# Six early maxima pairs at six points, and row loads of two parts each, in an attention and local-transformer kernel on eight cores

### Which function is being tuned?

```python
def reference(x, ...):                       # x: 1 x 4096 x 256
    xn = layernorm(x)
    return x + attn(xn) + ffn(xn)

def attn(x):                                 # 16 heads of 16, all 4096 x 4096 scores
    q, k, v = heads(x @ ((sigmoid(qkv_mask) > .5) * qkv_w).T)
    p = softmax(q @ k.T * 256 ** -0.5)       # row maxima are taken off before exp
    return (p @ v) @ ((sigmoid(out_mask) > .5) * out_w).T + gated_bias

def ffn(x):                                  # two layers, 8 heads of 64
    for l in range(2):                       # local attention over windows of 128
        x = x + local_attention(l2norm and rotary of shift_token(x) @ wqkv[l]) @ wo[l]
        x = x + gated_mlp(layernorm(shift_token(x)))
    return x
```

### Which lines change?

`EARLY` goes from 3 to 6, and each of the six early pairs gets a point of its own in the last chunk, in TensorE's and VectorE's programs alike; phase 0 then has 58 pairs, two in each of its first 29 slots, where it had 61 (three in three of the slots). The rows for the maxima are loaded with 32 rows (two parts) to a transfer in place of 16, which halves the number of transfers for `k_max` and `q_max`. In the fifth chunk the query rows of group 0 are loaded ahead of the keys, and those of group 1 only after the last keys.

```diff
@@ -210,7 +210,7 @@
     return STEPS_AT[(NC - 1) * PLACES + s]
 
 
-EARLY = 3
+EARLY = 6
 
 
 def spread_over(first, stop, total=MAXP):
@@ -276,8 +276,7 @@
 
 def early_parts(c, place):
 
-    n = EARLY // PLACES
-    return range(n * place, n * place + n) if c == NC - 1 else []
+    return [place] if c == NC - 1 else []
 
 
 def max_part(hg, i):
@@ -494,16 +493,18 @@
             def load_k_max(hg, hp, chunks, done):
                 cols = slice(chunks.start * CQ, chunks.stop * CQ)
                 for rg in range(2):
-                    for r, part in enumerate(K_MAX):
-                        at, row = 64 * rg + HD * r, (hg * HG + hp + 2 * rg) * HD
-                        sp.dma_start(k_max[at:at + HD, hp, cols], k_parts[part, row:row + HD, cols]).then_inc(done, 16)
+                    row = (hg * HG + hp + 2 * rg) * HD
+                    for at in range(64 * rg, 64 * rg + MROWS, 2 * HD):
+                        sp.dma_start(k_max[at:at + 2 * HD, hp, cols], k_parts[0:2, row:row + HD, cols]).then_inc(done, 16)
 
             def load_q_max(hg):
                 for hp in range(2):
                     for rg in range(2):
-                        for r, part in enumerate(Q_MAX):
-                            at, row = 64 * rg + HD * r, (hg * HG + hp + 2 * rg) * HD
-                            sp.dma_start(q_max[at:at + HD, hg % 2, hp, :], q_parts[part, row:row + HD, :]).then_inc(d_qm[hg % 2], 16)
+                        row = (hg * HG + hp + 2 * rg) * HD
+                        for part in range(2):
+                            at = 64 * rg + 2 * HD * part
+                            twice = q_parts[part:part + 1, row:row + HD, :].to_broadcast([2, HD, CQ])
+                            sp.dma_start(q_max[at:at + 2 * HD, hg % 2, hp, :], twice).then_inc(d_qm[hg % 2], 16)
 
             def load_q(hg):
                 rows = slice(hg * HG * HD, (hg + 1) * HG * HD)
@@ -538,14 +539,14 @@
                 if c == NC // 2:
                     for b in range(SPARE):
                         sp.wait_ge(d_parts[b], 16 * stored(split_of[c, False, 0], b))
+                    load_q_max(0)
                     for hp in range(2):
                         load_k_max(0, hp, range(0, NC // 2), d_km_half[0])
-                    load_q_max(0)
-                    load_q_max(1)
             for b in range(SPARE):
                 sp.wait_ge(d_parts[b], 16 * stored(len(SPLITS), b))
             for hp in range(2):
                 load_k_max(0, hp, range(NC // 2, NC), d_km_half[1])
+            load_q_max(1)
             sp.wait_ge(t_xT, NC)
             load_q(0)
             load_q(1)
@@ -757,11 +758,11 @@
                         after(pe, v_o, hg - 1)
                 if i % (MAXP // 2) == 0:
                     if hg == 0:
-                        pe.wait_ge(d_km_half[i // 32], 16 * 16)
+                        pe.wait_ge(d_km_half[i // 32], 8 * 16)
                     else:
-                        pe.wait_ge(d_km[i // 32], 8 * 16 * hg)
+                        pe.wait_ge(d_km[i // 32], 4 * 16 * hg)
                 if i == 0:
-                    pe.wait_ge(d_qm[hg % 2], 16 * 16 * (hg // 2 + 1))
+                    pe.wait_ge(d_qm[hg % 2], 8 * 16 * (hg // 2 + 1))
                 for rg in range(2):
                     r = slice(64 * rg, 64 * rg + MROWS)
                     ins = mm(ps[:, bank + rg, :], q_max[r, hg % 2, hp, w * P:w * P + P], k_max[r, hp, ch * CQ:ch * CQ + CQ],
@@ -1045,18 +1046,21 @@
                 first, second, third = (steps_in_chunk(c, place) for place in range(PLACES))
                 split_product(split_of[c, False, 0])
                 take(first, [0, 1])
+                early_maxima(c, 0)
                 chunk_values(c, 0)
                 take(first, [2, 3])
-                early_maxima(c, 0)
+                early_maxima(c, 1)
                 if c + 1 < NC:
                     chunk_transposed(c + 1)
                 take(second, [0, 1])
+                early_maxima(c, 2)
                 split_product(split_of[c, False, 1])
-                early_maxima(c, 1)
+                early_maxima(c, 3)
                 take(second, [2, 3])
+                early_maxima(c, 4)
                 chunk_values(c, 1)
                 take(third, [0, 1])
-                early_maxima(c, 2)
+                early_maxima(c, 5)
                 if c == 1:
                     split_product(split_of[c, True, 0])
                     split_product(split_of[c, True, 1])
```

### Where does the old version spend its time?

How to read it: one execution, slowest core, us unless ns; L and a number is a source line. 1 busy time by engine, 2 the same in 40 slices (tenths; PEclk the granted TensorE clock), 3 DMA queues, 4 the chain that set the end, 5 groups by cost and what they waited for, 6 DMA issues and landing times.

```text
span 846.5 us, 10967 instructions; the slowest of 8 cores (843.0 to 846.5 us)
## 1 busy us (share of the span) xinstructions
PE 736.0 (87%) x3882; PEld 311.7 (37%) x3882; DVE 510.7 (60%) x846; ACT 479.1 (57%) x986; POOL 155.3 (18%) x172
## 2 busy tenths in 40 slices
PE   4897978785969898999879888899998999999987
PEld 2464545432435322333423223233333332233433
DVE  6665758878954668775464776658866553311201
ACT  1654633231535547776553565587765556898672
POOL 3012253023220024110002031242120020511000
PEclk9989989896898999999989999999999999999989
DMA  7787577302140302455413030670320202220000
GB/s 206 202 217 190 138 220 151 71 1 43 19 64 1 43 8 40 105 85 97 76 67 83 1 63 7 97 124 31 51 41 10 38 2 42 59 51 1 1 0 26
DMA packets 37085, 58.60 MB, mean 69 GB/s; under 512 B 6375, under 2 KB 25191, under 8 KB 35747
## 3 DMA queue, kind: packets, MB, share of 16 engines
q1 hardware_dynamic: 31798, 43.87, 26.3%
q0 software_dynamic: 2064, 10.88, 4.6%
q10 hardware_dynamic: 3168, 3.15, 1.5%
HBM read 46.03 MB, written 11.80 MB: 68 GB/s over the span
## 4 chain that ended last, share of the span: by engine, by line
PE 62%; DVE 17%; ACT 10%; issue 7%; POOL 2%; DMA 1%; SPq 0%; ACTq 0%; DVEq 0%; POOLq 0%
PE ps L803 13%; PE ps L791 11%; DVE maxima L1429 9%; PE ps L767 7%; PE ps L957 7%; PE ps L855 6%; ACT arena L1151 5%; PE ps L970 4%; PE ps L925 2%; PE ps L892 2%; PE ps L916 2%; DMA k_stage<-in_x 1%; PE ps L904 1%; PE ps L1032 1%; PE ps L888 1%
## 5 line engine op out<-in xcount | busy, mean ns | idle before, releaser
L1429 DVE TENSOR_REDUCE maxima<-ps 128x2 f32<-128x1024 f32 x256 | 311.2, 1222 | 142.2 <-PE ps L767 141.4
L1151 ACT ACTIVATE arena<-ps 128x512 f32<-128x512 f32 x512 | 276.3, 599 | 161.4 <-PE ps L791 159.9
L791 PE MATMUL ps<-q_stage,k_stage 99*128 99x512 bf16 x512 | 163.0, 392 | 19.1 <-ACT arena L1151 12.2
L803 PE MATMUL ps<-arena,v_stage 128*32 128x512 f32 x1024 | 139.7, 619 | 0.0
L767 PE MATMUL ps<-k_max,q_max 64*128 64x512 bf16 x512 | 102.7, 400 | 38.5 <-DVE maxima L1429 31.5
L791 PEld LDWEIGHTS ps<-q_stage,k_stage 99*128 99x128 bf16 x512 | 35.5, 97 | 173.5 <-ACT arena L1151 97.9
L855 PE MATMUL ps<-wqkv,xT 128*128 128x512 f32 x148 | 72.9, 617 | 7.9 <-ACT kT L1127 4.6
L767 PEld LDWEIGHTS ps<-k_max,q_max 64*128 64x128 bf16 x512 | 24.7, 94 | 130.5 <-DVE maxima L1429 86.9
L671 POOL TENSOR_TENSOR arena<-arena,tab 128x256 f32<-128x256 f32 x48 | 34.3, 743 | 207.3 <-issue 178.7
L705 POOL TENSOR_TENSOR e_sb<-e_sb,rsum 128x512 f32<-128x512 f32 x38 | 39.4, 1038 | 162.5 <-DVE rsum L1521 162.5
L957 PE MATMUL ps<-e_sb,w 128*128 128x256 f32 (+3 forms) x240 | 59.1, 388 | 2.7 <-ACT e_sb L1207 2.7
(11 more groups left out here) (149 smaller groups left out, 742.1 us busy)
## 6 DMA issues: line engine op xcount, KB each, us to landing
k_stage<-k_parts SPq DMA_DIRECT2D x96, 128.0 KB, 5.2
k_parts<-k_stage SPq DMA_DIRECT2D x16, 384.0 KB, 5.7
k_max<-k_parts SPq DMA_DIRECT2D x48, 128.0 KB, 6.0
v_in<-v_tiles SPq DMA_DIRECT2D x16, 256.0 KB, 6.1
k_stage<-in_x ACTq DMA_DIRECT2D x6, 512.0 KB, 7.1
wqkv<-in_wqkv POOLq DMA_DIRECT2D x2, 1536.0 KB, 12.5
w<-in_w POOLq DMA_DIRECT2D x2, 1364.0 KB, 10.2
v_tiles<-v_in SPq DMA_DIRECT2D x4, 512.0 KB, 7.4
```

The source lines that it names most:

```text
L791: mm(ps[:, score_bank(hg, jt, h), :], k_stage[0:KALL, k % RING, h, at:at + P], q_stage[0:KALL, hg % 2, h, :], start=True, stop=True).then_ ...
L803: ins = mm(ps[VE * h:VE * h + VE, ACC, :], v_stage[:, k % 2, jt % KQT, VE * h:VE * h + VE], probs[:, e % PROBS, :], start=(jt == 0), stop= ...
L1151: nc.scalar.activation(probs[:, e % PROBS, :], ps[:, score_bank(hg, jt, h), :], ACT.Exp).then_inc(a_exp, 1)
L1429: v.tensor_reduce(maxima[:].rearrange("p (r x) c -> p r x c", r=2)[:, :, hp * QW + w, ch:ch + 1], ps[:, bank:bank + 2, :], AX.X, ALU.max). ...
```

### How long did it take before?

| | us |
|---|---|
| median of 3 runs | 849.67 (849.15 to 851.56) |
| profiled execution, time / span of its slowest core | 848.26 / 846.5 |
| TensorE matmuls busy | 736.0 (87%) |
| VectorE busy | 510.7 (60%) |
| ScalarE busy | 479.1 (57%) |
| first early maxima matmul / last `q_stage<-m_parts` load of phase 0 begins | 108.90 / 238.37 |

### What was expected?

It took VectorE and TensorE to set the pace by turns in phase 0, and a dependency in the last chunk; +3.6 - 3.0 - 0.3 - 0.8 = -0.5 us gave 849.2 us, range 845.5 to 852.5.

### What happened to the run time?

The kernel now needs 8.1% more time.

The kernel with the change took 918.6 us, against 849.8 us before: a ratio of 1.081 (95% interval 1.076 to 1.086), 69 us slower. The forecast was 849.2 us. Times are medians of all runs, and a ratio compares only runs in which neither half of the chip ran at a lower clock, so a ratio can differ a little from that of the two medians.

The account below looks back on a forecast made before the run.

Parts of the forecast that it names:

- With those rows issued in four transfers the landing comes earlier: End of phase 0: maxima rows land earlier, cutting TensorE's 1.82 us idle before the first scores; counted as 0.8 us gained.
- Later phases do not wait for these loads: Phases after phase 0: the changed loads of rows for the maxima hold nothing up there, so no time was counted.
- The strongest way to the other side: Last-chunk waits repeat at each point while phase 0 gives back only half: about 853.0 us; slower had chance 0.18.
- 3.6 us lost in the last chunk: Before the value product: key product behind the third pair, 1.9 us, plus waiting for a reduction and a half, 1.7 us.
- 3.0 us given back by three pairs fewer in phase 0: Phase 0: three pairs leave, 3.7 us of VectorE work, counted as 3.0 us gained where VectorE is the limit.
- 0.3 us from the freed queue in the fifth chunk: SyncE's queue is free some 11 us sooner for stores, but the waits run over GpSimd and VectorE: 0.3 us gained.

### Why was the prediction wrong?

The main cause of the loss is the way the key rows for the maxima are read from DRAM. A transfer whose source has an outermost count of two, two parts of 16 rows each, kept 2 of the 16 DMA engines busy (share 0.13, 53 GB/s); the same count of transfers, rows and bytes from one run of 32 rows kept all busy (195 to 228 GB/s). By the Trainium skill, "DMA: Bandwidth & Descriptors", section "Why a DMA increments its semaphore by 16 and not by 1", the number of engines is the largest up to 16 that divides the slowest dimension of both sides, dimensions of size 1 left aside. By that rule two divides two and 32 rows, and 32 rows on both sides give 16; both traces agree, with shares of 0.13 and 0.94 to 1.01. The small loads of the maxima rows, which release the next phase, wait behind that traffic: at the first change of phase 42 of their 48 packets moved between 244 and 248 us, and the other six at 260 us or later, when the keys' packets had ended. TensorE waited 21.64 and 22.74 us for them at the two later changes of phase, and idled 10.68 us at the first, where it had idled 1.82 us. With the two-part transfers alone taken back the kernel took 858.3 us in place of 918.6 us. With only the keys in two parts it took 920.1 us, and with only the queries 859.6 us.

Point by point:

- *"With those rows issued in four transfers the landing comes earlier", 0.8 us gained.* This is the step that failed, together with the sentence behind it, and the two carry 60 of the 69 us. It counted what a transfer costs SyncE to issue and took its transport as unchanged, since the bytes were. The issue did become shorter (2.50 us for four in place of some 3.5 us for eight), and the transport of one group's keys grew to 2.1 MB / 53 GB/s = 40 us. At the first change of phase, as a mean over the cores, the scores began 18.6 us after the issue of the rows, and 8.0 us after it with the transfers of 16 rows put back: between 10 and 11 us lost, where 0.8 us was to be gained.
- *Later phases do not wait for these loads*, so nothing was counted for them. True of the kernel before and false after, and the larger part of the loss. Before, the maxima rows were issued at 398.38 us without a wait of TensorE for them. The kernel as changed issues the rows for the last of the four phases with scores at 775.4 us, and with the transfers of 16 rows put back at 718.3 us (means over the cores); of these 57 us all but the 10 to 11 us of the first change fall at the two later ones. An answer of before about slack holds only while the traffic ahead stays as fast.
- *The strongest way to the other side*, waits that repeat in the last chunk, was given 853 us. That loss did occur, and was the minor one: 6.6 us, where 853 us allowed 3.3. The shape of the access pattern stood in no rival, so the range of 845.5 to 852.5 us could not hold the time.
- *3.6 us lost in the last chunk.* Right in mechanism and too small. With the six points alone, the time from VectorE's product of queries and norms to the last local transposition on TensorE grew, as a mean over the eight cores, from 11.4 to 18.1 us, by 6.7 us. The key product was counted at 1.88 us and took 3.78 us at half the clock (granted 0.50), behind an idle wait of 4.00 us. The fourth reduction waits for the split of that product (3.11 us on VectorE), which the prediction names and the sum leaves out. The sum also has 1.7 us for a reduction and a half, which at 1.22 us each are 1.8 us.
- *3.0 us given back by three pairs fewer in phase 0.* Mis-sized. From that transposition to the load of the maxima rows the mean over the cores fell from 119.1 to 118.3 us, 0.85 us. VectorE's busy time fell by 3.2 us on the cores compared, so most of it turned into waiting: it was not the limit in most of these slots. Together 6.7 - 0.85 = 5.8 us, beside a measured loss of 6.6 us (ratio 1.0078, 1.006 to 1.010).
- *0.3 us from the freed queue in the fifth chunk.* The new order alone made 1.0015 (0.999 to 1.004), no gain or loss that can be told from none. In the changed kernel the queue did come free at 93.4 us in place of 103.6 us, but nothing came of it: the key rows issued ahead of that point now moved at 53 GB/s, and TensorE waited 4.07 us for them before the first early pair, a wait that the forecast had not. The step from queries times norms to the last local transposition then took 12.5 us there and not 18.1 us, and the rows of phase 0 were issued at 245.0 us with all changes as with the six points alone, so this wait and those of the six points overlap.

The losses add up: 60 us by the transfers, 6.6 us by the six points and 1.3 us by the order, which by itself cannot be told from none, make 68 of the 69 us.

### What carries over to other kernels?

Before merging transfers, read the outermost count of both access patterns, since a gain of tenths of a microsecond per issue can cost a factor of four in rate (53 in place of 195 to 228 GB/s); put the 16 or 32 rows outermost and leave two parts as two transfers, or lay the parts out so that they are one run. After such an edit compare the DMA share of a busy stretch with that before, and look at small loads that queue behind. Independent work moved into a stretch that runs from wait to wait would by this belong behind the instruction that the others wait for, not ahead of it; no run here tried that order.

### What did the runs show of the hardware?

- SyncE's issue of a transfer can be held by the traffic ahead: eight query loads took 28.20 us to issue behind the keys' backlog and 5.19 us with the keys in transfers of 16 rows. A long issue in the trace pointed at the queries, and the keys were the cause.
- Issuing one two-part key transfer took a median of 0.60 us, against 0.42 us for the plain ones, of 16 as of 32 rows.
- A backlog on 2 of 16 engines delayed loads that were much smaller: the maxima rows took up to 23.9 us from issue to landing with only the keys in pairs, against 6.2 us at most before. Of the 48 packets of the rows of phase 0, which are cut up for all 16 engines, 42 moved at once and six only when the backlog had ended.
- During the wait of 21.64 us the granted clock fell from 1.00 to 0.50 (1.00 at 424 to 428 us, 0.55 at 428 to 432 us, 0.50 from there to 452 us; the lower level, 1.2 GHz), and the first two score matmuls behind the wait took 1.03 us in place of 0.60 us. So each wait cost somewhat more than its length.
